# Causal attention: some key tiles added onto others by accumulating transfers, sums at block ends, eleven probability buffers

**Trace summary.** One profiled execution on the slowest core, in us unless ns is written; L12 is line 12 of the kernel. 1 busy time (PEld: TensorE's weight loads), 2 busy tenths in 40 slices (PEclk: granted clock), 3 DMA queues, 4 the chain that ended last, 5 costly groups with the idle time before them and its releaser, 6 DMA issues. The chain is left out here.

```text
span 2558.5 us, 39425 instructions
## 1 busy us (share of the span) xinstructions
PE 2469.5 (97%) x13218; PEld 1726.4 (67%) x13218; DVE 1725.5 (67%) x3757; ACT 1437.7 (56%) x2764; POOL 1651.2 (65%) x1699
## 2 busy tenths in 40 slices
PE   8989999999999999997989999998999997999998
PEld 6865555555555555553767888887888886788886
DVE  3338887878787878761886565668565564777776
ACT  3214566666666666664775565567556563454553
POOL 4403868686868777676975766765666766455554
PEclk9978999999999999998989999999999998999999
DMA  7861121212121211101966454567454447574553
GB/s 249 273 190 37 35 62 37 61 40 61 37 65 34 67 46 52 47 22 50 332 236 179 140 166 135 159 200 205 135 165 138 155 152 247 181 231 132 144 154 102
DMA packets 232666, 329.59 MB, mean 129 GB/s; under 512 B 56560, under 2 KB 102672, under 8 KB 228240
## 3 DMA queue, kind: packets, MB, share of 16 engines
q1 hardware_dynamic: 195856, 283.47, 36.3%
q0 software_dynamic: 35968, 43.06, 5.8%
q10 hardware_dynamic: 640, 0.55, 0.1%
HBM read 180.63 MB, written 112.22 MB: 114 GB/s over the span
## 5 line engine op out<-in xcount | busy, mean ns | idle before, releaser
L846 ACT ACTIVATE p_probs<-p_ps_s 128x512 f32<-128x512 f32 (+3 forms) x1280 | 598.0, 540 | 340.6 <-PE p_ps_s L779 331.1
L1424 POOL DMA_DIRECT2D p_eT<-p_ex x1024 | 539.9, 536 | 268.8 <-DVE p_ex L1690 216.9
L877 DVE TENSOR_REDUCE p_parts<-p_ps_m 128x1 f32<-128x512 f32 x768 | 472.4, 682 | 92.8 <-PE p_ps_m L766 92.5
L731 POOL TENSOR_TENSOR p_added<-p_added,p_probs 128x2048 f32<-128x2048 f32 x112 | 513.6, 4586 | 20.6 <-ACT p_probs L846 8.4
L766 PE MATMUL p_ps_m<-k_m,q 96*128 96x512 f32 (+3 forms) x1280 | 476.6, 403 | 7.6 <-PEq L1965 3.5
L779 PE MATMUL p_ps_s<-q,k_e 98*128 98x512 f32 (+3 forms) x1280 | 451.1, 382 | 2.3 <-ACT p_probs L846 2.2
L766 PEld LDWEIGHTS p_ps_m<-k_m,q 96*128 96x128 f32 x1280 | 242.6, 192 | 181.5 <-DVE p_parts L877 89.8
L779 PEld LDWEIGHTS p_ps_s<-q,k_e 98*128 98x128 f32 x1280 | 238.3, 191 | 136.3 <-issue 57.7
L881 DVE CUSTOM_DVE_ANT_0 p_masked<-p_ps_m,p_mask 128x384 f32<-128x384 f32 (+3 forms) x512 | 223.8, 487 | 105.0 <-PE p_ps_m L766 98.1
L798 PE MATMUL p_ps_c<-p_probs,v_e 128*32 128x512 f32 (+3 forms) x2560 | 288.3, 541 | 4.7 <-POOL p_probs L716 4.6
L1824 POOL TENSOR_TENSOR p_acc<-p_acc,logit 128x512 f32<-128x512 f32 x112 | 162.4, 1450 | 152.5 <-ACT logit L1877 149.3
(11 more groups left out here) (190 smaller groups left out, 4791.3 us busy)
## 6 DMA issues: line engine op xcount, KB each, us to landing
logits_t<-logit SPq DMA_DIRECT2D x32, 1024.0 KB, 5.0
p_eT<-p_ex POOLq DMA_DIRECT2D x1024, 32.0 KB, 2.1
logit<-logits_t SPq DMA_DIRECT2D x128, 256.0 KB, 3.5
q<-q_t SPq DMA_DIRECT2D x96, 256.0 KB, 4.6
c_first<-L_ffn_W_dram SPq DMA_DIRECT2D x64, 256.0 KB, 5.7
p_x<-L_attn_x_dram SPq DMA_DIRECT2D x32, 256.0 KB, 5.4
q_t<-p_f_hi SPq DMA_DIRECT2D x32, 256.0 KB, 6.0
q_t<-p_f_lo SPq DMA_DIRECT2D x32, 256.0 KB, 6.1
```

Source lines behind the costliest of these rows:

```text
L731: pool.tensor_tensor(a[:, :, :], first[:, :, :], probs[s % RING][:, :, :], ALU.add).then_inc(s_add, 1)
L846: act.activation(probs[s % RING][:, h, q0:BLK], ps_s[:, u % ST_BANKS, q0:BLK], ACT.Exp).then_inc(s_exp, 1)
L877: dve.tensor_reduce(to, bank, AX.X, ALU.max).then_inc(s_taken, 1)
L1424: pool.dma_start(eT[r][p * QD:(p + 1) * QD, i, :, :], ex[i * QD:(i + 1) * QD, 2 * r:2 * r + 2, bass.ts(p, P)]).then_inc(s_eT[r], 16)
```

**Timings so far.**

| What | Value |
|---|---|
| Median of 3 runs | 2562.74 us (2562.68 to 2563.24) |
| The profiled execution's own time | 2560.52 us |
| Its span in the profile | 2558.5 us |
| TensorE busy over the span | 2469.5 us (97%) |
| VectorE, ScalarE, GpSimd busy | 1725.5, 1437.7, 1651.2 us |
| Attention's first and last context products start | 196.5 and 1198.9 us |
| Exponentials (line 846), 200 to 1150 us: busy, idle before | 565.5, 329.8 us |
| Share of the 16 transfer engines in use, 200 to 1150 us | 0.18 |
| 1024 KB transfers elsewhere in the kernel, issue to landing | 5.0 us (median) |

**Task.**

```python
scores = jnp.einsum('bqgsd,bkgd->bgsqk', q, k) * scale
causal = jnp.arange(n)[:, None] < jnp.arange(n)[None, :]
scores = jnp.where(causal, -jnp.inf, scores)
attn = jax.nn.softmax(scores, axis=-1)
ctx = jnp.einsum('bgsqk,bkgd->bqgsd', attn, v)
...
return ctx @ Wo + bo
```

**Patch.** Nine tiles of each pass, 72 in all, listed in `PAIRS`, are no longer multiplied with ones: after the context products have read a tile's partner, a transfer issued by GpSimd adds the tile onto the partner in place, and the partner goes the way it went before. GpSimd adds up 14 times a pass instead of 17. The tiles that are neither added nor moved are multiplied with ones at the block's end (`late_sums`), in one of the banks that the maxima use, as are the block's added tiles (`block_sums`); the two results are transposed one by one and added by VectorE. The bank of the sums goes to the maxima, which have four instead of three; there are eleven buffers of probabilities instead of eight, three masked buffers instead of four, and the expert squares share a buffer with the output weights. The model behind the order knows the new work, and lets runs of packed products grow to 3,000 ns (1,700 before).

```diff
-RING = 8
-ST_BANKS, M_BANKS = 3, 3
+RING = 11
+ST_BANKS, M_BANKS = 3, 4
...
-ADDED = [[], [0, 1, 2, 3], [0, 1, 2, 3, 4, 5, 7], [0, 1, 3, 4, 5, 6, 8, 9, 11]]
+MOVING = 4
+
+ADDED = [[], [0, 1, 3], [0, 1, 2, 3, 5, 6, 7], [0, 2, 4, 6, 7, 9, 11]]
+PAIRS = [{}, {2: 0, 5: 3}, {4: 3, 9: 7}, {1: 0, 3: 2, 5: 4, 8: 7, 10: 9}]
...
+def late(n):
+
+    return [s for s in range(FIRST[n], END[n]) if not is_added(s) and not is_moved(s)]
...
+ADD, LANDING = 4570, 7100
...
-def plan(fed=1500, lead=300, longest=1700, idle=50, press=0, near=0):
+def plan(fed=1500, lead=300, longest=3000, idle=20, press=0, near=0):
...
             def add(s):
...
+                if moved_onto(s):
+                    pool.wait_ge(*landed(moves_onto(s)))
...
+            def move(s):
+                i, q0, a = place("move")[s], first_query(s), partner(s)
+                pool.wait_ge(s_exp, 4 * s + 4)
+                pool.wait_ge(s_ctx, a + 1)
+                if on_diagonal(s):
+                    pool.wait_ge(s_sel, diagonals_to(s))
+                earlier = moves_onto(a, STEPS[s][1])
+                if earlier:
+                    pool.wait_ge(*landed(earlier))
+                if i > MOVING:
+                    pool.wait_ge(*landed(i - MOVING))
+                pool.dma_start(out=probs[a % RING][:, :, q0:BLK], in_=probs[s % RING][:, :, q0:BLK],
+                               accum_op=ALU.add).then_inc(s_move[i % MOVING], 16)
...
                 for h in range(HPG):
                     part = slice(h * HD, (h + 1) * HD)
                     mm = pe.matmul(ps_c[part, 0, q0:BLK], v_e[:, kt, :], probs[s % RING][:, h, q0:BLK],
                                    start=s == FIRST[n], stop=last)
-                if not is_added(s):
+                mm.then_inc(s_ctx, 1)
+
+            def late_sums(n):
+                at = bank("late", n)
+                tiles = late(n)
+                for s in tiles:
+                    q0 = first_query(s)
                     for h in range(HPG):
                         part = slice(h * HD, (h + 1) * HD)
-                        mm = pe.matmul(ps_d[part, 0, q0:BLK], ones[:, :], probs[s % RING][:, h, q0:BLK],
-                                       start=s == first_direct(n), stop=last and not ADDS[qb])
-                mm.then_inc(s_ctx, 1)
+                        mm = pe.matmul(ps_m[part, at, q0:BLK], ones[:, :], probs[s % RING][:, h, q0:BLK],
+                                       start=s == tiles[0], stop=s == tiles[-1])
+                mm.then_inc(s_late, 1)
...
             def block_sums(n):
...
+                at = bank("sums", n)
+                pe.wait_ge(s_add, adds_to(FIRST[n] + ADDED[BLOCKS[n][1]][-1]))
+                for h in range(HPG):
+                    part = slice(h * HD, (h + 1) * HD)
+                    mm = pe.matmul(ps_m[part, at, :], ones[:, :], added[n % 2][:, h, :], start=True, stop=True)
+                mm.then_inc(s_sum, 1)
...
                     if is_added(s - RING):
                         act.wait_ge(s_add, adds_to(s - RING))
+                    elif is_moved(s - RING):
+                        act.wait_ge(*landed(place("move")[s - RING]))
+                    else:
+                        act.wait_ge(s_late, STEPS[s - RING][0] + 1)
                 act.activation(probs[s % RING][:, h, q0:BLK], ps_s[:, u % ST_BANKS, q0:BLK], ACT.Exp).then_inc(s_exp, 1)
...
+            def flip_late(n):
+                dve.wait_ge(s_late, n + 1)
+                dve.transpose(sums_t[:, 0, :], ps_m[:, bank_slots()["late", n][0], :]).then_inc(s_flip, 1)
+
+            def flip_sums(n):
+                dve.wait_ge(s_sum, SUMS_TO[n])
+                dve.transpose(sums_t[:, 1, :], ps_m[:, bank_slots()["sums", n][0], :]).then_inc(s_flip, 1)
+
             def inverse(n):
+                dve.wait_ge(s_flip, n + 1 + SUMS_TO[n])
...
+                    dve.tensor_reduce(total[:, :], columns, AX.X, ALU.add).then_inc(s_tot, 1)
```

More of the change, by code:

```diff
@@ L356 @@
 M_LEAD = 80
-ADDED = [[], [0, 1, 2, 3], [0, 1, 2, 3, 4, 5, 7], [0, 1, 3, 4, 5, 6, 8, 9, 11]]
+MOVING = 4
+ADDED = [[], [0, 1, 3], [0, 1, 2, 3, 5, 6, 7], [0, 2, 4, 6, 7, 9, 11]]
+PAIRS = [{}, {2: 0, 5: 3}, {4: 3, 9: 7}, {1: 0, 3: 2, 5: 4, 8: 7, 10: 9}]
 ADDS = [max(len(a) - 1, 0) for a in ADDED]
-ADDS_TO = [sum(ADDS[qb] for _, qb in BLOCKS[:n + 1]) for n in range(NBK)]
 SUMS_TO = [sum(ADDS[qb] > 0 for _, qb in BLOCKS[:n + 1]) for n in range(NBK)]
@@ L389, in is_added, with is_moved, partner, moved_onto @@
     return kt in ADDED[BLOCKS[n][1]]
-def first_direct(n):
-    return min(s for s in range(FIRST[n], END[n]) if not is_added(s))
-def adds_to(s):
+def is_moved(s):
     n, kt = STEPS[s]
-    qb = BLOCKS[n][1]
-    return ADDS_TO[n] - ADDS[qb] + max(ADDED[qb].index(kt), 1)
+    return kt in PAIRS[BLOCKS[n][1]]
+def partner(s):
+    n, kt = STEPS[s]
+    return FIRST[n] + PAIRS[BLOCKS[n][1]][kt]
+def moved_onto(s):
+    n, kt = STEPS[s]
+    return kt in PAIRS[BLOCKS[n][1]].values()
+def late(n):
+    return [s for s in range(FIRST[n], END[n]) if not is_added(s) and not is_moved(s)]
 def unit_width(u):
@@ L416, in __init__ @@
     def __init__(self):
-        self.pe = self.act = self.dve = self.pool = 0.0
+        self.pe = self.act = self.dve = self.pool = self.dma = 0.0
         self.packed, self.again, self.run = False, False, 0.0
         self.maxed, self.scored, self.expd, self.chosen, self.summed = {}, {}, {}, {}, {}
-        self.rows, self.taken, self.flipped, self.done = {}, {}, {}, {}
+        self.rows, self.taken, self.flipped, self.done, self.freed = {}, {}, {}, {}, []
+        self.landed, self.added, self.used, self.added_up = {}, {}, {}, {}
+        self.jobs = []
         self.work, self.moves = [], []
-        self.groups, self.stall = 0, {"m": 0, "s": 0, "c": 0}
+        self.groups, self.stall = 0, {"m": 0, "s": 0, "c": 0, "r": 0}
     def matmul(self, ready, columns):
@@ L440, in packed_products, with bank_free @@
         self.packed = True
+    def bank_free(self):
+        return self.freed[-M_BANKS] + self.HOP if len(self.freed) >= M_BANKS else 0
     def maximum_ready(self, u):
@@ L445, in maximum_ready, with ring_free @@
             return INF
-        return max(self.maxed[u - M_BANKS] + self.HOP if u >= M_BANKS else 0,
-                   self.scored[4 * END[n - QB] - 1] + 6000 if n >= QB else 0)
+        return max(self.bank_free(), self.scored[4 * END[n - QB] - 1] + 6000 if n >= QB else 0)
+    def ring_free(self, s):
+        s -= RING
+        if s < 0:
+            return 0
+        if s not in self.done:
+            return INF
+        n = STEPS[s][0]
+        if is_moved(s):
+            return max(self.done[s], self.landed.get(s, INF))
+        if is_added(s):
+            return max(self.done[s], self.added.get(s, INF))
+        return self.used.get(n, INF)
     def scores_ready(self, s, h):
         n, u = STEPS[s][0], 4 * s + h
-        if n not in self.rows or (s >= RING and s - RING not in self.done):
+        if n not in self.rows or self.ring_free(s) == INF:
             return INF
@@ L456, in context_ready @@
         n = STEPS[s][0]
-        if 4 * s + 3 not in self.expd or (s == FIRST[n] and n > 0 and n - 1 not in self.flipped):
+        if 4 * s + 3 not in self.expd or on_diagonal(s) and s not in self.chosen:
             return INF
         return self.HOP + max(self.chosen[s] if on_diagonal(s) else self.expd[4 * s + 3],
-                              max(self.taken[n - 1], self.flipped[n - 1]) if s == FIRST[n] and n > 0 else 0)
+                              self.taken[n - 1] if s == FIRST[n] and n > 0 else 0)
     def maximum(self, u):
@@ L468, in maximum @@
         self.maxed[u] = self.dve
+        self.freed.append(self.dve)
         self.work.append(("maximum", u, None))
@@ L477, in maximum, with run_jobs @@
             self.moves.append((self.maxed[u], "maxima keys", (it + 1, c)))
+    def run_jobs(self, until):
+        while self.jobs:
+            best = None
+            for j, (ready, kind, s) in enumerate(self.jobs):
+                r = ready()
+                if r < INF and (best is None or r < best[0]):
+                    best = (r, j)
+            if best is None or max(best[0], self.pool) > until:
+                return
+            r, j = best
+            _, kind, s = self.jobs.pop(j)
+            begin = max(self.pool, r)
+            if kind == "select":
+                self.pool = self.chosen[s] = begin + 650
+            elif kind == "add":
+                self.pool = self.added[s] = begin + ADD
+                n, kt = STEPS[s]
+                two = ADDED[BLOCKS[n][1]][:2]
+                if kt == two[1]:
+                    self.added[FIRST[n] + two[0]] = self.pool
+                if kt == ADDED[BLOCKS[n][1]][-1]:
+                    self.summed[n] = self.pool
+            elif kind == "move":
+                self.pool = begin + 820
+                self.dma = max(self.pool + LANDING - 4900, self.dma) + 4900
+                self.landed[s] = self.dma
```

(183 more changed lines are left out.)

16 lines of the change are left out of this document (4 added, 12 removed).

**Outcome.** The kernel now needs 1.4% less time.

The changed kernel takes 2525.14 us (median of 4 runs, 2524.41 to 2528.95) against 2562.71 us (the three runs before and a fourth): a ratio of 0.9857, 95% interval [0.9839, 0.9874], or 37.6 us less. The execution profiled is the slowest of the four, 2528.95 us with a span of 2527.2 us, so that the two profiles differ by only 31.6 us (2560.52 - 2528.95).

The account below looks back on a forecast made before the run. The prediction took TensorE, busy 946 of 950 us, to set the attention stage's time. From 2,563 us it took 39 for removed products and 15 for fewer changes, and added 6 for new waits: 2,515 us, range 2,490 to 2,548.

Parts of the forecast that it names:

- 39 us from removed products: Attention stage, TensorE: 2,816 columns of products with ones a pass go, 44 full tiles at 0.89 us, about 39 us less.
- 15 us from fewer changes between packed and other products: TensorE in attention: one-product tiles run three together instead of two, so fewer changes between packed and unpacked products; 15 us less.
- 6 us of new waits, at block ends where sums share the maxima's banks: Block ends in attention: sums share the maxima's banks with VectorE, so new waits add about 6 us.
- The way to a slower kernel, 72 transfers that each cost 1 us: Attention: accumulating transfers land late and stop TensorE 1 us each, 72 us against 54 saved, 2,581 us; chance of slower 0.14.

**Why the prediction came out as it did.**

The main cause of the measured outcome is the TensorE work that the change took away: products with ones for 2,816 query columns a pass, in a stage in which TensorE is busy 99% of the time. With as many columns of packed products put back into the changed kernel, and its transfers, buffers, banks and limits of the order left as changed, it took 2559.55 us instead of 2525.14: 34.4 of the 37.6 us returned.

- **39 us from removed products.** The prediction took 44 full tiles at 0.89 us. The tiles cost 34.4 us when put back, and 4.5 us a pass in the middle of the stage (passes 2 to 7 of eight) where 4.9 was predicted. The term held to about a tenth.
- **15 us from fewer changes between packed and other products.** This step failed. The row it was estimated from, a product that starts 0.08 us later behind a run, does not give 15 us: for the 42 entries into runs that passes 2 to 7 lost (138 instead of 180) it is 3.4 us. An entry costs more than that, 0.30 us of time inside the runs, but the saving did not reach the total. With the old limits on the order (runs of packed products up to 1,700 instead of 3,000 ns) the changed kernel has 31 more entries and takes the same time in these passes (698.4 against 697.8 us): with the longer runs the products outside them take 8.7 us longer. That long runs leave VectorE and ScalarE without new scores would explain it, but no run shows this. The whole kernel took 2529.23 us with the old limits, not to be told from 2525.14 by the intervals.
- **What else the middle gained.** Passes 2 to 7 gained 39.1 us, and the products account for 26.8. The other 12.3 us are not the eleven buffers alone (in the kernel before they changed nothing, ratio 0.9997), nor the limits, nor GpSimd's additions (at half their size the middle moved by 1.4 us). With the products put back, 9.4 of the 12.3 us lie outside the packed runs, among scores and maxima (439.8 against 449.2 us before). The waits of TensorE's weight loads for VectorE, 200 to 1150 us, point to the fourth bank for the maxima; before (us in total, times, longest):

```profile
PEld p_ps_m L766 <- DVE p_parts L877: 86.1, 236, 1.2
...
PEld p_ps_m L766 <- DVE p_parts L881: 29.4, 72, 2.1
```

and after:

```profile
PEld p_ps_m L942 <- DVE p_parts L1068: 23.2, 59, 1.0
...
PEld p_ps_m L942 <- DVE p_parts L1064: 21.0, 78, 1.4
```

  They fell from 115.5 to 44.2 us; no run changed only the bank, and the order is new too, so the cause of these 12.3 us stays open.
- **6 us of new waits, at block ends where sums share the maxima's banks.** The sign was right, the place was not. At the shared banks the weight loads of the sums waited for VectorE for 1.8 us in all, 200 to 1150 us (0.7 for the late sums, 1.1 for the added ones). The bill came at the two ends of the stage. Behind the seventh pass, where the maxima run out (the last one starts at 1101.55 us), the kernel now takes 7.5 us longer than before (132.7 against 125.3 us): two of GpSimd's additions, 9.42 us, come after the last masks, and the last sums wait for them. Additions of half the size shortened this part by 12.1 us, and the whole kernel by 12.2 us; the two last ones account for 4.6 us of that, and the rest came ahead of them. The first pass gained nothing in the profiled execution: TensorE's granted clock was 0.89 over 200 to 360 us instead of 0.97, and in the run with the products back, at 0.97, the pass ended 7.2 us sooner. In the changed kernel the clock fell (from 1.00 to 0.50 between 241 and 242 us) while TensorE was paced by VectorE; why it stayed low longer in some runs than in others was not isolated.
- **The way to a slower kernel, 72 transfers that each cost 1 us.** They landed late, 7.7 us against 5.0 us for a plain transfer of the same size elsewhere in the kernel. But without them the kernel took 2518.49 us, so all 72 together cost about 6.6 us, and in the middle passes 1.6 us; part of the rest goes with the higher clock of that run's first pass. So the landing stayed off TensorE's path. That eleven buffers and a partner that was ready long before are the reason is likely but not shown, as no run had the transfers with fewer buffers.

The predicted 2,515 us were 10 us below the measured time: in the profiled execution a gain of 6.5 us a pass was had in six passes of eight, while the two ends lost 7.8 us together. That the forecast came as near as this is partly luck, as the 15 us credited to fewer changes did not come and 12.3 us of open cause stood in their place.

**What to carry to other kernels.**

Price removed work by a steady pass, and then ask of the first and the last pass separately whether the same engine bounds them: at the end of a pipeline a second engine's queue (here GpSimd's additions) can be last. A saving in changes between kinds of products has to be measured on the whole loop: here what the longer runs saved inside, the products outside them lost again. Work that an off-path transfer engine can do, here at a price of about 6.6 us for 72 additions of 768 KB or 1 MB, can be a good trade for time on the bounding engine.

**What the runs showed of the hardware.**

- Accumulating transfers of 1 MB between on-chip buffers landed 7.7 us after their issue (median; 6.4 to 10.1 us over all 72, those of 768 KB among them), and GpSimd's additions took 4,767 ns on average in the kernel with them against 4,589 ns without.
- The granted clock of TensorE fell to its lower level (1.00 to 0.50) between 241 and 242 us, during a stretch in which the engine ran maxima at VectorE's pace (seven products in 3.50 us). With additions of half the size it fell at the same place without any wait of TensorE (0.72 from 241 to 242 us, then 0.50). The Trainium skill's page "TensorE: Matmul & The Clock Gate", section "What's actually happening", says that the low level, 1.2 GHz, is the default and that activity releases the engine to 2.4 GHz. The trace agrees with the two levels, with products of 512 columns 0.43 and 0.235 us apart.
